# Rounded weights of the second head group and of the first output come by casting transfers, not by copies on ScalarE

### What is the reference?

```python
def _bi_wkv(r, k, v, w, u, time_emb):        # conditioning: scans over time, both ways
    a, b = a * decay + ekv_t, b * decay + ek_t
    ...
    out = sigmoid(r) * num / maximum(den, 1e-8) * (0.8 + 0.2 * tf)
k, q, v = (einsum('ihd,bpd->biph', W, x) for W in (W_K, W_Q, W_V))   # 16 heads of 128
attn = softmax(causal(einsum('biph,biqh->biqp', k, q)) / sqrt(128))
out = einsum('df,bqf->bqd', W_O, z_flat)                             # z = attn @ v
x = x + attention(cond(x, f))
x = x + experts(cond2(x, f))                                         # top 2 of 8
```

### What was edited?

Ten copies on ScalarE go (all of group 1, and the two of the output weights of group 0). In their place GpSimd issues four transfers that read the same weights from HBM a second time and write them, cast to fp32r, into `w_hi`: queries and keys of group 1 (1,024 KB) before the two sums of the first conditioning, the output weights of group 0 (512 KB) after the second subtraction, the values of group 1 (512 KB) after the fourth, and the output weights of group 1 (512 KB) after the sixth. The subtractions of these parts wait for the two transfers instead of for ScalarE. Everything else keeps its order.

```diff
--- before.py
+++ after.py
@@ -81,14 +81,6 @@
 
 
 REFILL_ACT = (
-    ("qk", 1, 0, 0, "E"),
-    ("qk", 1, 1, 0, "E"),
-    ("v", 1, 0, 1, "M"),
-    ("qk", 1, 2, 1, "E"),
-    ("v", 1, 1, 1, "M"),
-    ("qk", 1, 3, 3, "E"),
-    ("o", 1, 0, 9, "M"),
-    ("o", 1, 1, 9, "E"),
     ("qk", 2, 0, 25, "E"),
     ("qk", 2, 1, 26, "M"),
     ("v", 2, 0, 26, "E"),
@@ -271,6 +263,8 @@
     turned, pT_hi_done, pT_ready = sem("turned"), sem("pT_hi_done"), sem("pT_ready")
     pv_done, z_hi_done, z_half, z_ready = (sem(n) for n in ("pv_done", "z_hi_done", "z_half", "z_ready"))
     o_done, x_added = sem("o_done"), sem("x_added")
+
+    rounded = {(kind, g): sem(f"rounded_{kind}{g}") for kind, g in (("qk", 1), ("o", 0), ("v", 1), ("o", 1))}
     tanh_done, y2_done, y2hi_done, y2lo_done = (sem(n) for n in ("tanh_done", "y2_done", "y2hi_done", "y2lo_done"))
     logits_done, gate_step, gate_soft, gates_done = (sem(n) for n in ("logits_done", "gate_step", "gate_soft", "gates_done"))
     gT_done, gT_copied, based, base_added = (sem(n) for n in ("gT_done", "gT_copied", "based", "base_added"))
@@ -394,9 +388,19 @@
 
         def refill(kind, g, part):
             hi, lo = {"v": (whi_v, wlo_v), "qk": (whi_qk, wlo_qk), "o": (whi_o, wlo_o)}[kind]
-            pool.wait_ge(hi, g * PARTS[kind] + part + 1)
+            if (kind, g) in rounded:
+                landed = {"v": raw_v, "qk": raw_qk, "o": raw_o}[kind]
+                pool.wait_ge(landed, g * 16 + 16)
+                pool.wait_ge(rounded[kind, g], 16)
+            else:
+                skipped = sum(k == kind and n < g for k, n in rounded)
+                pool.wait_ge(hi, (g - skipped) * PARTS[kind] + part + 1)
             pool.tensor_tensor(w_view(w_lo[:, g % 2], kind, part), w_view(raw, kind, part),
                                w_view(w_hi[:, g % 2], kind, part).bitcast(F32), ALU.subtract).then_inc(lo, 1)
+
+        def load_rounded(kind, g):
+            slots = {"qk": slice(SLOT_Q, SLOT_K + 1), "v": slice(SLOT_V, SLOT_V + 1), "o": slice(SLOT_O, SLOT_O + 1)}[kind]
+            pool.dma_start(w_hi[:, g % 2, slots], ap["weights"][g, :, slots]).then_inc(rounded[kind, g], 16)
 
         def products(n):
             b, w = CONDS[n]
@@ -482,14 +486,19 @@
         pool.tensor_scalar(t0[:, EUK], t0[:, EUK], EXP_LIMIT, None, ALU.min).then_inc(f_pool, 1)
         pool.wait_ge(f_pool, 1)
         pool.tensor_tensor(t0[:, EKV], t0[:, EUK], cols(fT, 0), ALU.mult).then_inc(f_pool, 1)
+        load_rounded("qk", 1)
         pool.wait_ge(f_pool, 2)
         for c in range(CB):
             pool.wait_ge(f_dve, 9 + c)
             pool.tensor_tensor(t0[:, XN, c], t0[:, EKV, c], t0[:, GN, c], ALU.add).then_inc(f_pool, 1)
         for h in range(GH):
             refill("qk", 0, h)
+            if h == 1:
+                load_rounded("o", 0)
+        load_rounded("v", 1)
         for part in range(2):
             refill("v", 0, part)
+        load_rounded("o", 1)
         products(1)["ekv"]()
         for u in range(UNITS):
             if u >= 4:
@@ -708,8 +717,6 @@
         first_y_high(0)
         cond(1)["exps"]()
         first_y_high(1)
-        for part in range(2):
-            refill("o", 0, part)
         qk_high(0)
         qk_high(1)
         do(-1, "E")
```

### What did one profiled run look like?

The page is one execution under the profiler, slowest core; times in us unless marked ns, Lnnn a source line. Parts: engine busy times, 40 slices in busy tenths (PEclk is TensorE's granted clock), DMA queues, the critical chain, the costliest instruction groups (busy, mean ns, idle before and its releaser), DMA issues.

```text
span 358.0 us, 7425 instructions
## 1 busy us (share of the span) xinstructions
PE 339.3 (95%) x2396; PEld 316.4 (88%) x2396; DVE 308.7 (86%) x890; ACT 252.1 (70%) x685; POOL 222.5 (62%) x235
## 2 busy tenths in 40 slices
PE   0867999999999999999999999999999999999996
PEld 0766889999999999999999999999999989888885
DVE  4977999899999899999998999899756796879865
ACT  5779887989878969887977897888857856321000
POOL 5867887866855597979857996686863635121000
PEclk9999899999999999999999999999999999999999
DMA  4570008200000000013100013100000000000000
GB/s 141 211 236 2 0 2 267 64 28 2 2 0 3 1 2 2 0 61 118 36 24 3 2 43 136 60 2 0 3 0 3 2 0 3 0 0 31 30 31 29
DMA packets 4549, 14.14 MB, mean 39 GB/s; under 512 B 776, under 2 KB 1824, under 8 KB 3872
## 3 DMA queue, kind: packets, MB, share of 16 engines
q1 hardware_dynamic: 4368, 13.67, 11.3%
q10 hardware_dynamic: 144, 0.01, 0.0%
HBM read 12.61 MB, written 1.05 MB: 38 GB/s over the span
## 4 chain that ended last, share of the span: by engine, by line
PE 86%; DVE 6%; ACT 2%; issue 1%; DVEq 0%
PE psQK L1090 10%; PE psQK L1092 10%; PE psQK L1091 10%; PE psT L1160 6%; PE psS L1090 5%; PE psO L1090 5%; PE psO L1091 4%; PE psO L1092 4%; PE psV L1090 4%; PE psZ L1176 4%; PE psV L1091 4%; PE psV L1092 4%; PE psS L1092 4%; PE psS L1091 4%; PE psS L1145 2%; PE psZ L1178 2%
## 5 line engine op out<-in xcount | busy, mean ns | idle before, releaser
L433 POOL TENSOR_SCALAR prob<-prob,rsum 128x256 f32<-128x256 f32 x60 | 60.0, 1000 | 45.1 <-DVE rsum L890 44.8
L655 ACT ACTIVATE prob<-prob,ntop 128x256 f32<-128x256 f32 (+1 forms) x128 | 57.2, 449 | 33.6 <-DVE ntop L882 33.3
L1090 PE MATMUL psQK<-y_hi,w_hi 128*128 128x256 f32 x256 | 73.3, 286 | 1.4 <-DVE y_lo L812 1.4
L1092 PE MATMUL psQK<-y_hi,w_lo 128*128 128x256 f32 x256 | 72.8, 285 | 0.0
L1091 PE MATMUL psQK<-y_lo,w_hi 128*128 128x256 f32 x256 | 72.7, 284 | 0.0
L439 POOL TENSOR_TENSOR z_lo<-z_lo,z_two 128x256 fp32r<-128x256 f32 x64 | 49.0, 765 | 25.9 <-DVE z_lo L908 25.7
L398 POOL TENSOR_TENSOR w_lo<-raw,w_hi 128x512 fp32r<-128x512 f32 x40 | 52.3, 1324 | 6.1 <-ACT w_hi L516 6.0
L1090 PEld LDWEIGHTS psQK<-y_hi,w_hi 128*128 128x128 f32 x256 | 49.1, 192 | 3.1 <-POOL w_lo L398 1.2
L894 DVE TENSOR_TENSOR qk<-psQK,qk 128x512 fp32r<-128x512 f32 x64 | 43.6, 682 | 7.7 <-ACT qk L643 7.2
L1091 PEld LDWEIGHTS psQK<-y_lo,w_hi 128*128 128x128 f32 x256 | 49.2, 192 | 1.2
L1092 PEld LDWEIGHTS psQK<-y_hi,w_lo 128*128 128x128 f32 x256 | 49.2, 192 | 0.0
(11 more groups left out here) (173 smaller groups left out, 1041.7 us busy)
## 6 DMA issues: line engine op xcount, KB each, us to landing
raw<-in_weights SPq DMA_DIRECT2D x5, 1024.0 KB, 6.5
raw<-in_weights SPq DMA_DIRECT2D x10, 512.0 KB, 4.5
out<-fT SPq DMA_DIRECT2D x8, 128.0 KB, 1.7
fT<-in_fT SPq DMA_DIRECT2D x2, 256.0 KB, 5.5
xT<-in_xT SPq DMA_DIRECT2D x2, 256.0 KB, 6.7
fT<-in_fT SPq DMA_DIRECT2D x1, 512.0 KB, 5.7
xT<-in_xT SPq DMA_DIRECT2D x1, 512.0 KB, 5.2
expert_b<-in_expert_b SPq DMA_DIRECT2D x2, 8.0 KB
```

What stands on the lines that cost most here:

```text
L433: pool.tensor_scalar(prob[:, k, P:3 * P], prob[:, k, P:3 * P], rsum[:, k, 1:2], None, ALU.mult).then_inc(shared, 1)
L655: ins = act.activation(prob[:, k, lo:hi], prob[:, k, lo:hi], ACT.Exp, scale=-1.0, bias=ntop[:, k, q:q + 1], accum_out=ssum[:, k, q:q + 1])
L1090: pe.matmul(out, ah, bh, start=first and k == 0, stop=False)
L1092: ins = pe.matmul(out, al, bh, start=False, stop=last and k == n - 1)
```

### How fast was the old version?

| | |
|---|---|
| time, median of 3 | 359.58 us |
| span of the profiled execution | 358.0 us |
| TensorE busy | 339.3 us (95%) |
| VectorE busy | 308.7 us (86%) |
| ScalarE busy | 252.1 us (70%) |
| GpSimd busy | 222.5 us (62%) |
| read from HBM | 12.61 MB |
| one copy of a weight part to `w_hi` on ScalarE (L516) | 0.62 us |
| one subtraction to `w_lo` on GpSimd (L398) | 1.29 us |
| ScalarE's share of the chain that ended last | 2% |

### Faster or slower?

Change in run time: +0.58%.

The changed kernel took 361.48 us (median of 5, 361.35 to 363.45) against 359.58 us before: a ratio of 1.0058, 95% interval 1.0044 to 1.0072. It is slower by about 1.9 us, and ScalarE does less.

What follows compares the result with a forecast made beforehand. TensorE was taken as full from about 48 us, so only the start-up could move the end. 359.6 us, less 0 to 0.5 for the copies, plus 0 to 1 for eaten slack, gave 359.8 us; range 358.3 to 362.0 us.

Steps and rivals of the forecast that it cites:

- the likeliest case: Whole kernel: 359.8 us, no change; within 0.2% of the time before was given a chance of 0.40.
- No gain from the eight copies of the start-up: Before 48 us: taking eight copies of 0.62 us from ScalarE brings little of 1.14 us, 0 to 0.5 us.
- another chain: Start-up: TensorE's hole of 2.37 us ahead of 35.32 us ends behind first values that follow the scores of unit 2.
- the whole 1.14 us: Start-up, pair of ScalarE copies at 27.32 us: if all they hold back arrived, 358.4 us; faster by over 0.2%: 0.25.
- The last two copies worth nothing: Copies of the output weights of group 1, where TensorE is full from 55 us: their removal gains nothing.
- About 1 us for an issue on GpSimd: Start-up: three issues of about 1 us each delay the product at 19.67 us; no row prices one.
- the slack of 3.36 us: Start-up: from the end of GpSimd's product at 20.95 us to the scan using it at 24.31 us.
- the strongest way to slower: Start-up: issues hold GpSimd 2 us each, 6 us against 3.4 of slack; 2.6 us passed on, 362.2 us; slower: 0.35.
- The raw weights of group 1 landing in time: Start-up: asked for about 1 us later, landing in 6.5 us, with 1.3 us of slack left before TensorE wants the subtractions.
- The sum: Whole kernel: 359.6, less 0 to 0.5, plus 0 to 1 us, giving 359.8 us.
- the eaten slack: Start-up: slack used up by GpSimd's delay and the later raw weights, put at 0 to 1 us of added time.

### Why the likeliest case missed

The main cause: the change moved GpSimd's subtractions of the weights against VectorE's work, in the start-up by issues of 0.58 us put between them and near 65 us by taking away a wait for ScalarE that had kept one of them back, and instructions of VectorE that met them were held, for one subtraction or for a whole run of them. In the changed kernel a clamp of VectorE took 2.95 us instead of 0.50 us at 18 us, and a product 1.60 us instead of 0.69 us at 65 us. With the issues placed in GpSimd's idle waits and its subtractions put behind VectorE's work again by two waits, all four transfers kept, the kernel took 359.77 us, a ratio to the kernel before of 1.0003 (0.9994 to 1.0012), against 361.48 us (1.0058) as changed. These edits were made together. Of the 1.9 us only the part near 65 us, 0.70 us, was also taken back by an edit of its own; the start-up's part is read from the trace of the changed kernel, where TensorE's first scores wait 1.78 us for VectorE instead of 0.77 us.

Point by point:

- **No gain from the eight copies of the start-up.** The prediction gave 0 to 0.5 us, since TensorE ran without a gap at the pair of copies that held something back (1.14 us) and its next hole ended behind another chain. That held: with the copies gone, and GpSimd's subtractions held back to where they had been, the time was that of the kernel before, not the 358.4 us that the whole 1.14 us would have given.
- **The last two copies worth nothing.** Wrong in kind. The prediction argued that TensorE was full there (10.00 of 10.00 us from 55 to 65 us), so nothing could be won. But something could be lost: GpSimd had waited 1.15 us for one of these copies, and without that wait its subtraction went ahead of VectorE's product. To hold only that subtraction back took the changed kernel from 361.48 to 360.78 us.
- **About 1 us for an issue on GpSimd.** It was 0.57 to 0.58 us for 512 KB and 0.78 us for 1,024 KB. The product that they delay ended at 22.41 us, 2.77 us ahead of the scan that uses it (25.18 us); the slack of 3.36 us was not used up, and the strongest way to slower (issues of 2 us, 362.2 us) did not happen.
- **The raw weights of group 1 landing in time.** Right: GpSimd waited 1.79 us for them, and started the subtractions at 25.77 us against 25.80 us.
- **The sum.** The step that failed is the one that made GpSimd's delay cost only what its results were late, 0 to 1 us "for the eaten slack"; no slack ran out, so by that step the cost is 0. It left out VectorE's own instructions: they need no result of these subtractions and were still held while they ran. No term stood for that in the sum, and it accounts for the 1.9 us measured. The likeliest case, 359.8 us and no change, missed. The range of 358.3 to 362.0 us held 361.48 us by luck, since neither of its ends was built on what happened.

What the runs leave: that the two engines share a way into SBUF is inferred from when each instruction ended, in every trace. The Trainium skill, in "SBUF — State Buffer", section "Who interferes with whom", names the pair of ports that VectorE and GpSimd share, for clamps of this kind and for VectorE instructions with two inputs in SBUF, and says that whoever comes first holds it for the whole instruction. The traces agree on which instructions are held: the clamp, the product and scans with both operands in SBUF, while a scan with one operand in PSUM took its usual 0.68 us beside subtractions (27.38 us in the changed kernel). On how long, part of them agree: in four traces a scan waited for no more than one subtraction and got in ahead of the next (0.92 to 1.74 us instead of 0.67 us). The others do not: by that rule a clamp would wait for one subtraction, 1.28 us; here it stood through two (2.95 us, and 2.88 us with a memset and no transfer ahead of them), one scan stood through three (3.85 us), and one for 3.90 us against a run of two that it had started 0.84 us ahead of. In the kernel before VectorE got in between two subtractions: its clamp started at 18.06 us, took 0.50 us, and the subtraction that began at 18.23 us took 1.49 us for 1.28. Why at some boundaries and not at others, and whether an issue of GpSimd can begin a hold, no run settles.

### What carries over to other kernels?

When work is taken off an engine that is not the bottleneck, ask what its waits had been spacing: here the wait for ScalarE's copy kept a subtraction of GpSimd behind VectorE's product, and its loss was 0.7 of the 1.9 us by which a ScalarE with 5 us less to do made the kernel slower. A small shift of GpSimd can cost VectorE more than the shift: with one issue of 0.58 us ahead of the subtractions the clamp took 2.36 us, with two 2.95 us, with none 0.50 to 0.60 us. So look in the trace for instructions of unchanged shape that last longer, before looking at waits. To mend it, put the order between the two engines down with a wait, and put issues of GpSimd into its idle stretches; in the start-up, letting one instruction of VectorE through moved the loss to the next.

### What did the runs show of the hardware?

- A clamp of VectorE that met a run of back-to-back GpSimd subtractions ended 0.33 to 0.35 us after GpSimd had come to the instruction behind the run, in five traces: at 20.86 us for 20.51 us, 20.43 for 20.10, 20.83 for 20.49, and so on. In none of the five did it get in between two subtractions. In four of the five traces in which two scans ran beside a run of subtractions from about 25 us on, a scan did: it waited for no more than one subtraction, took 0.92 to 1.74 us, and the subtraction behind it took 1.66 to 1.68 us instead of 1.28 us.
- A scan that writes to PSUM but reads two operands from SBUF is held as well (3.90 us instead of 0.67 us). The clamp is held as long without a transfer: with a memset of 0.58 us in the place of the issue it took 2.88 us. That scan of 3.90 us, though, started while GpSimd worked on issues, and another at the same place took 0.68 us.
- Casting transfers landed 8.0 us (512 KB) and 8.9 us (1,024 KB) after their issue, while the DMA engines were about full (DMA share 0.93 from 15 to 25 us). The plain ones took 4.3 and 6.8 us, as medians over the whole kernel and so mostly at other loads.
- TensorE's granted clock fell to 0.50 (1.2 of 2.4 GHz) for some 3 us in seven of eleven traces, behind holes of TensorE: from 36 to 40 us in the kernel before, at about 27 us with the clamp let through first. In an eighth it stood there from 26 to 32 us, from within a hole of 4.90 us on. The late fall seems to cost little: the kernel with the issues in GpSimd's idle waits and its subtractions behind VectorE's work had none, with a span of 357.8 us against 358.0 us. Two kernels were traced with a fall of 3 us that began at 26 to 27 us, in executions of 362.80 and 363.14 us; their shortest executions, untraced, took 361.07 and 361.15 us.
